# Feed-forward's end to second attention: one product, one load and twenty unread products moved or added

**Profiler page.** How to read it: one execution, slowest core, us unless ns; L and a number is a source line. 1 busy time by engine, 2 the same in 40 slices (tenths; PEclk the granted TensorE clock), 3 DMA queues, 4 the chain that set the end, 5 groups by cost and what they waited for, 6 DMA issues and landing times.

```text
span 393.4 us, 6822 instructions
## 1 busy us (share of the span) xinstructions
PE 341.5 (87%) x2370; PEld 214.5 (55%) x2372; DVE 285.3 (73%) x833; ACT 212.3 (54%) x388; POOL 111.9 (28%) x133
## 2 busy tenths in 40 slices
PE   8969976886155775999999999998889999999996
PEld 3523434664022434666666766675655455556995
DVE  5699788397786766688787898984856646655664
ACT  3868625566361636788787787885144444442000
POOL 5510001322055107354454453550006712100000
PEclk9999999899566697899999999999569999999999
DMA  8200000000000035399100000000000000000001
GB/s 238 98 1 2 0 2 0 0 2 2 0 0 0 1 109 129 118 144 274 37 2 2 1 2 2 2 2 2 1 0 0 0 2 0 0 2 2 1 2 53
DMA packets 11360, 12.12 MB, mean 31 GB/s; under 512 B 1812, under 2 KB 9983, under 8 KB 11135
## 3 DMA queue, kind: packets, MB, share of 16 engines
q1 hardware_dynamic: 10799, 11.37, 11.4%
q10 hardware_dynamic: 528, 0.33, 0.4%
HBM read 9.59 MB, written 2.10 MB: 30 GB/s over the span
## 4 chain that ended last, share of the span: by engine, by line
PE 70%; DVE 18%; ACT 7%; issue 2%; DMA 1%; POOL 1%; DVEq 0%; ACTq 0%
PE psum L696 16%; PE psum L800 12%; PE psum L816 7%; PE psum L711 7%; PE psum L686 5%; PE psum L768 2%; DVE y L1285 2%; PE psum L430 2%; PE psum L393 2%; PE psum L441 2%; PE psum L460 2%; DVE stats L1268 2%; PE psum L785 2%; PE psum L412 1%; PE psum L386 1%
## 5 line engine op out<-in xcount | busy, mean ns | idle before, releaser
L1564 DVE CUSTOM_DVE_ANT_0 ring<-psum,const 128x512 f32<-128x512 f32 x128 | 80.6, 686 | 19.9 <-PE psum L686 19.9
L1091 ACT ACTIVATE big<-psum 128x512 f32<-128x512 f32 x128 | 69.4, 599 | 15.9 <-PE psum L696 14.0
L1228 POOL TENSOR_SCALAR ring<-ring,tmax 128x512 f32<-128x512 f32 x80 | 55.1, 693 | 57.8 <-DVE tmax L1564 57.7
L696 PE MATMUL psum<-const,ring 128*128 128x128 f32 x512 | 68.1, 284 | 0.0
L696 PEld LDWEIGHTS psum<-const,ring 128*128 128x128 f32 x512 | 56.8, 144 | 14.8 <-issue 7.6
L800 PE MATMUL psum<-big,arena 128*128 128x512 f32 x112 | 50.9, 594 | 0.1
L888 ACT ACTIVATE big<-psum 128x512 f32<-128x512 f32 (+3 forms) x34 | 21.7, 642 | 22.7 <-PE psum L544 8.4
L1144 ACT ACTIVATE sg<-psum 128x512 f32<-128x512 f32 x28 | 16.7, 597 | 31.3 <-PE psum L800 31.2
L711 PE MATMUL psum<-big,vpad 128*32 128x256 f32 x512 | 30.9, 382 | 0.5 <-ACT big L1091 0.5
L800 PEld LDWEIGHTS psum<-big,arena 128*128 128x128 f32 x112 | 19.9, 190 | 20.2 <-issue 20.2
L1185 POOL TENSOR_TENSOR big<-big,nmx 128x616 f32<-128x616 f32 x8 | 9.7, 1214 | 62.0 <-DVE nmx L1425 62.0
(11 more groups left out here) (265 smaller groups left out, 583.8 us busy)
## 6 DMA issues: line engine op xcount, KB each, us to landing
arena<-in_w SPq DMA_DIRECT2D x2, 1024.0 KB, 12.3
qk_parts<-arena SPq DMA_DIRECT2D x12, 128.0 KB, 2.1
big<-qk_parts SPq DMA_DIRECT2D x8, 128.0 KB
big<-qk_parts SPq DMA_DIRECT2D x8, 96.0 KB
x<-in_x SPq DMA_DIRECT2D x2, 256.0 KB, 3.8
big<-qk_parts SPq DMA_DIRECT2D x8, 64.0 KB
out_x<-x SPq DMA_DIRECT2D x2, 256.0 KB, 2.3
const<-in_const SPq DMA_DIRECT2D x1, 486.5 KB
```

The source lines that it names most:

```text
L696: last = pe.transpose(bank[4 + i % 3][:, k * P:(k + 1) * P], tw[:, i % 8, k * P:(k + 1) * P], ident)
L1091: act.activation(pT[:, pair % 2, i % 2, :, (j // 2) * P:(j // 2 + 1) * P], bank[4 + i % 3].rearrange("p (k n) -> p k n", k=4), ACT.Exp, sc ...
L1228: pool.tensor_scalar(tw[:, i % 8, :], tw[:, i % 8, :], -1.0, tmax[:, i % 8:i % 8 + 1], ALU.mult, ALU.add).then_inc(s["shifted_pool"], 1)
L1564: dve.tensor_tensor_reduce(out=tw[:, i % 8, :], in0=bank[i % 4], in1=cst("dist")[:, at:at + S], scale=1.0, scalar=-3.0e38, op0=ALU.mult, o ...
```

**Old kernel.**

- time, median of 3: 394.08 us (391.49 to 397.65)
- the profiled execution's own time: 395.23 us
- its span: 393.4 us
- busy, share of the span: PE, DVE, ACT, POOL: 87%, 73%, 54%, 28%
- chain that ended last, by engine: PE 70%, DVE 18%, ACT 7%, issue 2%, DMA 1%, POOL 1%

**Computes.**

```python
# layer 0, feed-forward, 8-bit fake quantisation of the activations
xq = _act_fake_quant(x, clip_x[0])
gate = jnp.einsum('bsh,ih->bsi', xq, _weight_fake_quant(w_gate))
up = jnp.einsum('bsh,ih->bsi', xq, _weight_fake_quant(w_up))
h = _act_fake_quant(jax.nn.silu(gate) * up, clip_down[0])   # scale: max |h| over everything
return jnp.einsum('bsi,hi->bsh', h, _weight_fake_quant(w_down))

# layer 1, attention on the normed x, 16 heads of 8
q = (x @ Wq.T).reshape(b, s, h, d)
k = (x @ Wk.T).reshape(b, s, h, d)
v = (x @ Wv.T).reshape(b, s, h, d)
attn = jnp.einsum('bqhd,bkhd->bhqk', q, k) * scale
attn = attn * dist_w
attn = jax.nn.softmax(attn, axis=-1)
out = jnp.einsum('bhqk,bkhd->bqhd', attn, v).reshape(b, s, e)

# layer 1, cross part: a linear recurrence over the 77 context rows (depool), then a gather
_, s = jax.lax.associative_scan(comb, (a_b, u), axis=1)
depool = s.reshape(bsz, plen, D_MODEL)
```

**Modification.** The depooling product moves ahead of the wait for the scale, of the product that broadcasts it and of eight unread products. One of the key loads of the first heads (`TERM_RUNS[1][1]`, two DMAs) moves from SyncE's queue to ScalarE's, between the copy of the second half's transposed norm and the first parts of its projections. Eight unread products into bank 1 follow the last value projection, and four into bank 5 follow the first scores.

```diff
--- before.py
+++ after.py
@@ -354,7 +354,6 @@
                     store_part(sp, 0, w, n)
             for run in TERM_RUNS[0]:
                 load_run(sp, 0, 0, run, heads_loaded[0], FIRST_HEADS)
-            load_run(sp, 0, 1, TERM_RUNS[1][1], heads_loaded[0], FIRST_HEADS)
             load_run(sp, 0, 1, TERM_RUNS[1][3], heads_loaded[0], FIRST_HEADS)
             for w in range(2):
                 for run in TERM_RUNS[w]:
@@ -387,10 +386,10 @@
                     last.then_inc(yT_psum, 1)
 
 
-            def keep_busy(n):
+            def keep_busy(n, at=5):
 
                 for _ in range(n):
-                    pe.matmul(bank[5], lhsT=ident_bf[:, :], rhs=wguT[:, 0:512], start=True, stop=True)
+                    pe.matmul(bank[at], lhsT=ident_bf[:, :], rhs=wguT[:, 0:512], start=True, stop=True)
 
             pe.wait_ge(s["idle_ready"], 1)
             for _ in range(4):
@@ -610,11 +609,11 @@
                     pe.matmul(bank[1][0:SC, B:nb], lhsT=cst("ones", SC)[:, 0:SC], rhs=trilens, start=True, stop=True).then_inc(s["cs_psum"], 1)
             pe.wait_ge(s["hmax_ready"], 1)
             pe.transpose(bank[0][0:1, 0:P], amax[:, 1:2], ident).then_inc(s["hmaxT_psum"], 1)
+            pe.wait_ge(s["upd_ready"], 1)
+            pe.matmul(bank[4][0:SC, 0:B * D], lhsT=cst("lmat", SC), rhs=upd[:, :, :], start=True, stop=True).then_inc(s["dep_psum"], 1)
             pe.wait_ge(s["gsh_ready"], 1)
             pe.matmul(bank[1][:, 0:2], lhsT=cst("ones", 1), rhs=gsc[:, 1, :], start=True, stop=True).then_inc(s["gshb_psum"], 1)
             keep_busy(8)
-            pe.wait_ge(s["upd_ready"], 1)
-            pe.matmul(bank[4][0:SC, 0:B * D], lhsT=cst("lmat", SC), rhs=upd[:, :, :], start=True, stop=True).then_inc(s["dep_psum"], 1)
 
             def down_products(b):
 
@@ -666,6 +665,7 @@
             transpose_y(3, (1,))
             project_q1(1)
             project_v1(1)
+            keep_busy(8, 1)
             pe.wait_ge(s["vpad_ready"], 4)
             pe.wait_ge(s["resid1_ready"], 4)
 
@@ -721,6 +721,7 @@
                 last.then_inc(s["o_psum"], 1)
 
             scores(0)
+            keep_busy(4)
             for n in range(2 * NPAIR):
                 if n + 1 < 2 * NPAIR:
                     scores(n + 1)
@@ -1065,6 +1066,7 @@
             deviation(3, 1)
             load_run(act, 0, 1, TERM_RUNS[1][2], heads_loaded[0], FIRST_HEADS)
             copy_yT(3, 1)
+            load_run(act, 0, 1, TERM_RUNS[1][1], heads_loaded[0], FIRST_HEADS)
             first_parts(1)
             second_parts(1)
             act.wait_ge(s["vpad_ready"], 2)
```

**Effect.** Faster: a run takes 1.5% less time than it did.

The changed kernel takes 389.0 us (median of 4 runs, 386.31 to 389.7) against 394.09 us before (median of 4, 391.49 to 397.65). The ratio is 0.9846 with a 95% interval from 0.9803 to 0.9889: faster, clear of the noise, and short of 2%: by 5.1 us by the medians, by 6.1 us by the ratio (4.4 to 7.8 us by its interval). The ratios leave out single executions far longer than the rest, such as one of 1802.88 us among 17 of the kernel before. The profiled execution took 389.45 us, its span is 387.6 us.

The account below looks back on a forecast made before the run. The prediction took a chain of short steps across TensorE, VectorE and ScalarE to bound the kernel: 394.1 us, less 3.6 for earlier quantised values and 2.2 for the held clock, gives 388.3 us, range 385.0 to 392.0.

Parts of the forecast that it names:

- The quantised values come 3.6 us sooner, and all behind them shifts by it.: Feed-forward quantisation: with the depooling product ahead of the scale, values ready at 126.04 instead of 129.65 us; later stages follow.
- The clock might rise earlier, worth up to 1 us.: Denser stretch before the projections: TensorE's granted clock might rise earlier, worth up to 1 us, not in the sum.
- The load falls into ScalarE's wait and is worth nothing.: Key load moved to ScalarE: falls into its wait for the projections, worth nothing by itself.
- Unread products hold 2.4 GHz for the first transposes, 2.2 us.: Around the first scores: eight unread products fill 2.15 us idle, four the next gap; holding the clock saves 2.2 us.
- What the sum left out: The forecast's sum, 394.1 - 3.6 - 2.2 = 388.3 us, had no term for a slower second half's projection.
- the first part: Depooling product moved ahead of the scale, so ScalarE scales the hidden values sooner: 3.6 us less.

**Why the prediction was right, and where it was not.**

The forecast was 388.3 us in a range of 385.0 to 392.0; 389.0 us were measured (ratio 0.9846, interval 0.9803 to 0.9889, which is 4.4 to 7.8 us less than before). The main cause of the gain is that ScalarE no longer waits for the depooling product before it scales the feed-forward's hidden values. With that product alone moved the kernel took 0.9869 of the time before (0.9811 to 0.9926), about 5 us; with only the twelve unread products added it took 0.9926 (0.9902 to 0.9951), about 3 us; with only the key load moved 1.0021 (0.9993 to 1.0049), nothing gained. By the ratios the parts add up to 8.1 us where the whole change gives 6.1; the product's interval alone is 2.3 us wide to either side, so the sum and the whole are not shown to differ. That the forecast lies within 1 us of the median is finer than these runs can confirm.

- **"The quantised values come 3.6 us sooner, and all behind them shifts by it."** Right in mechanism, and nearly in size. Counted from TensorE's transpose of the largest magnitudes, ScalarE's part of the values came after 5.85 us instead of 9.35, and the norm's statistics 3.4 us sooner. That the wait, and not TensorE's order, was the cost is shown by the kernel in which TensorE's order stayed and only ScalarE's copy of the product was moved behind its scaling: ratio 0.9898 (0.9823 to 0.9973), and up to the second half's projection 3.8 us less than in the profile before, 2.9 less than in that with only the load moved.
- **"The clock might rise earlier, worth up to 1 us."** Not shown to be the change's. Ahead of the norm's transposes stand unread products, six and then four. In the profile before they ran at the lower clock for longer, and the transposes began 1.51 us after VectorE had begun on the normed rows (135.43 and 133.92); in the changed kernel it was 0.40 us (130.27 and 129.87). From the transpose of the magnitudes to there it was 15.13 us before and 10.65 after, 4.48 us less. But with only the unread products around the scores added, and with only the load moved, that stretch took 14.14 and 14.13 us, with the same 0.40 and 0.41 us behind the rows. Against these the changed kernel is 3.5 us shorter, no more than the scaling's earlier start accounts for; the other 1 us came from the one execution that was profiled before.
- **"The load falls into ScalarE's wait and is worth nothing."** Right as far as the ratio of 1.0021 above tells for the load alone; a kernel with all the other parts and without the moved load was not run.
- **"Unread products hold 2.4 GHz for the first transposes, 2.2 us."** The size was right: from the first scores to the first product with the values 10.73 us instead of 13.13, 2.40 less, and 16 transposes in 2.06 us instead of 3.67. Other profiles without the unread products have 12.45 to 13.13 us there, so 1.7 to 2.4 us is what they were worth. The reason given for it, that eight products have to fill the 2.15 us of idle time ahead of the scores, failed as the prediction put it. With those eight taken out of the changed kernel, and only the four among the scores left, the transposes still took 2.06 us, although the clock was low at the first scores (1.03 us for four), and the ratio was 0.9858 (0.9837 to 0.988) where the whole change has 0.9846.
- **What the sum left out.** It took the second half's projection to run as before. In the changed kernel's profile it ran at 1.2 GHz, 3.61 us instead of 1.98, which gave back 1.63 of the 6.70 us gained around it against the one profile of the kernel before (4.30 ahead of it and 2.40 behind). This is not a fixed price of the change: the same four products, after the same idle times, took 1.98 us in the profiles of the kernel before and with the product, the unread products or the load alone, and 3.50 to 3.78 in those of the changed kernel, without the eight, and with ScalarE's copy moved. With six more unread products ahead of it the projection was quick, and the ratio was no better, 0.9857 (0.9834 to 0.988); ScalarE then began the norm's root 1.0 us after its operand was there, held behind a key load that waited for stores. All three slow ones are kernels in which ScalarE scales sooner, but so are two of the five quick ones. Why the low stretch falls there stays open.

On that last point the Trainium skill, TensorE: Matmul & The Clock Gate, section "Part 1: The HAM clock gate", says that the clock gate watches TensorE's activity on a schedule that runs free of the kernel's start, so that a change of clock falls differently from run to run. The profiles here, one of each kernel, cannot show this for that projection (1.98 us in five of them, 3.50 to 3.78 in three). That the clock differs between executions of one kernel is shown by the kernel before: over one set of 16 executions its mean granted clock was 0.904 to 0.925, and the two with the lowest took 397.05 and 397.97 us, the longest.

On the first point the Trainium skill, TensorE: Matmul & The Clock Gate, section "Architectural detail: the array is 16× 32×32, not 1× 128×128", gives ScalarE's queue as strict first in, first out. The trace of the kernel before agrees: ScalarE's scale was there at 122.24 us, and its scaling began at 126.60, right behind the copy that stood ahead of it. With the copy moved behind the scaling, it began at 122.61, 0.03 us after the scale was there (122.42 + 0.16).

**What to carry to other kernels.**

In an in-order engine a copy that nobody needs soon, but whose operand comes late, blocks all that is behind it: look for an engine that stands idle although the operand of its next useful step is there, and move the producer ahead or the copy behind. Of a wait so removed, expect what is left to the next operand, not the whole idle time: here 3.5 us, up to VectorE's rounding, of the 4.4 us (122.24 to 126.60) in which the scale was there and ScalarE did not scale. Unread products that hold the clock pay where a dense stretch begins; a few inside the stretch's first gaps may do as well as many before it, and the gain must be judged over many executions, as a low stretch can come out elsewhere.

**What the runs showed of the hardware.**

The clock level at one and the same place differs between executions whose work just ahead is the same: four 512-column projections took 1.98 us or 3.50 to 3.78. Over one set of 16 executions of the kernel before, the mean granted clock ranged from 0.904 to 0.925 and the time from 393.03 to 397.97 us. So a stretch is better compared over several kernels in which nothing ahead of it was changed than in one profile before and one after: here that takes 1 us off what the first part seemed to gain.

Unread products put in to hold the clock are themselves a delay when it is low. In the profile before, nine recorded ones ran in 4.25 us (3.19 + 1.06), and the transposes behind them began 1.51 us after the rows that they turn; in the changed kernel ten ran in 2.50 us (1.46 + 1.04), and the transposes began 0.40 us after. In two other profiles in which nothing ahead was changed, ten ran in 3.28 us, and the transposes began 0.40 and 0.41 us after.
